# Loading a ring of product rows straight from SBUF, four rows at a time, with the products on half of TensorE's rows

## The chip, the cores and the metric

The kernel runs on one core of a Trainium2 chip. The metric is the device time of one execution in microseconds. Beside it stands one execution that the hardware profiler took, with its trace.

## The reference

Two graph layers work on 6250 nodes with 160 features (64 scalars, 32 vectors of 3) and on 100,000 edges, which are sorted by their target `dst`. Each layer is followed by a residual sum and a layer norm. The change concerns layer 0 alone, whose messages are a tensor product of the features of the node at `col` (that is `dst`) with the edge's 32 attributes:

```python
xs, xv = _split(x, MUL0_N, MUL1_N)
es, ev = _split(e, MUL0_E, MUL1_E)
s1 = jnp.einsum('ea,eb,abc->ec', xs, es, W1) * (1.0 / np.sqrt(MUL0_N * MUL0_E))
s2 = jnp.einsum('eai,ebi,abc->ec', xv, ev, W2) * (1.0 / (np.sqrt(3.0) * np.sqrt(MUL1_N * MUL1_E)))
v1 = jnp.einsum('ea,ebi,abc->eci', xs, ev, W3) * (1.0 / np.sqrt(MUL0_N * MUL1_E))
v2 = jnp.einsum('eai,eb,abc->eci', xv, es, W4) * (1.0 / np.sqrt(MUL1_N * MUL0_E))
...
messages = tp @ Wm + bm
agg = jax.ops.segment_sum(messages, row, num_segments=N_NODES)
upd = jnp.concatenate([node_features, agg], axis=-1) @ Wu + bu
return node_features + upd
```

The messages are summed by `row` (that is `src`), for which the edges are not sorted.

## The kernel before

The kernel has three stages, one after the other: the front stage (`front_phase`), layer 0's node stage (`layer0`), and layer 1 (`layer1_edges`, `layer1_nodes`). Only the front stage's order of work changes.

**Product table.** For each of 49 blocks of 128 nodes the front stage multiplies the nodes' features with the weights. A node gets 32 rows of 160 numbers (one row for each edge attribute): a block's table `g` has 128 partitions (nodes) of 32 x 160 numbers, 20,480 bytes a partition. Two tables alternate. The table is made in six units a block (`unit`, lines 482 to 497). The first four are matmuls of 128 rows by 512 columns (L492); the last two have two matmuls of 256 columns each (L495, L496). Their left side is one of four copies of x (`x_alone`), in which only 32 or 64 of 128 rows hold features and the rest are zero, so that one weight tile `wa` or `wb` of 128 rows serves all. ScalarE copies each unit from PSUM to `g` (`take_unit`, L591 to L598).

**Over DRAM into the ring.** When a block's table is full, ScalarE's queue stores it to `products` in DRAM (L602), and `load_unit` (L610, L612) loads it back in another layout: four nodes make a quad, and a quad's 4 x 32 rows of 160 numbers lie over the 128 partitions of the ring, `quad_ring`. A unit of the ring is 16 quads, half a block; there are 98 units, and the ring has room for five. As a window of four quads can cross the ring's end, the first three quads of each unit that lands in place 0 are loaded a second time behind the end (L612).

**Spreading the edges.** The 784 tiles of 128 edges go in 392 pairs and 196 batches (four tiles). For a batch SP loads the ids (`id_rows`, one row of 1 KB, L420) and the features (`front_work`, 32 rows of 2 KB, L421). ScalarE copies the features to all four quarters of the partitions (`spread_features`, L620, three copies). VectorE builds four matrices a batch that hold an edge's attributes at its node's place in the window (`build`, L807 three times, L810 twice), from node ids that TensorE spreads over the partitions with a one-row matmul (`spread_ids`, L517). TensorE multiplies them with the ring's quads (`expand`, L540 and L545: seven matmuls a pair). ScalarE copies the messages out (`copy_pair`, L629, L631), and GpSimd scatters them to `placed` in DRAM by `src` (L459).

**The order.** Each engine's order is written out. TensorE takes eight pairs a block, and between them the six units of the block three ahead (`produce`). At every fourth pair it waits for the ring's unit two further on. ScalarE copies pairs and units in the same order and issues ring loads at every fourth pair. SP issues, in order: a batch's two loads, when the batch three before it is built; at the third of a block's four batches x for a later block (L410 to L413); once a block, in the first half, the clearing of part of `placed` (L424); and one late weight load (L445). GpSimd issues nothing but the scatters.

At the very start SP issues four loads: `src_int` (128 rows), the edges' targets `grid` (49 rows of 8 KB, named `front_work`, L320), `next_first` (49 rows of 4 bytes, L321) and `src_col` (128 rows, L323).

A slow path in `layer0`, taken only when the edges do not fit the fast path's room, reads the table `products` from DRAM by row. These inputs don't take it.

Of the kernel before, what the change touches and what calls it, by code (L numbers as in the profile page):

```python
# [146 lines left out]
def build_program(nc, t, out):  # L147
    ctx = ExitStack()
    with ctx:
# [48 lines left out]
        v.src_col = sb("src_col", [P, TILES])  # L198
        v.dst_col = sb("dst_col", [P, TILES])
        v.src_int = sb("src_int", [P, TILES], I32)  # L200
        v.dst_int = sb("dst_int", [P, TILES], I32)
# [21 lines left out]
def front_phase(nc, t, v):  # L223

    with ExitStack() as local:
# [14 lines left out]
        RING = 5  # L240
# [12 lines left out]
        tile_first = v.src_col[:].bitcast(I32)  # L253
# [3 lines left out]
        message = sb("message", [P, TILE_RING, RW])  # L257
        slots_now = [sb(f"slots_now{g}", [P, SET], I32) for g in range(SLOT_SETS)]
        wa, wb = sb("w_first", [P, 512]), sb("w_second", [P, 256])
        alone = [[sb(f"x_alone{k}{m}", [P, P]) for m in range(4)] for k in range(2)]  # L260
# [35 lines left out]
        g_out = [sem(f"g_out{k}") for k in range(2)]  # L296
# [17 lines left out]

        with nc.Block() as block:

            @block.sync
            def _(sp):
                sp.dma_start(v.src_int[:], t["src_cols"]).then_inc(first_loads, 16)
# [35 lines left out]
            def _(act):  # L355
                act.dma_start(wa[0:S, :], t["w1"]).then_inc(first_loads, 16)
                act.dma_start(wb[0:S, :], t["w3"]).then_inc(first_loads, 16)
                for i in range(2):
                    act.dma_start(wa[64 + 32 * i:96 + 32 * i, :], t["w2"]).then_inc(first_loads, 16)
                    act.dma_start(wb[64 + 32 * i:96 + 32 * i, :], t["w4"]).then_inc(first_loads, 16)  # L360

            @block.vector
            def _(dve):
                for k in range(2):
                    for m in range(4):
                        dve.memset(alone[k][m][:], 0.0)
# [9 lines left out]
                dve.wait_ge(first_loads, 16 * 7)  # L376
                dve.tensor_scalar(bucket_int, v.src_int[:], 7, None, ALU.logical_shift_right).then_inc(apart, 1)
                dve.tensor_scalar(local_int, v.src_int[:], P - 1, None, ALU.bitwise_and).then_inc(apart, 1)
                for weight, k in ((wa[0:S, :], K1), (wa[S:P, :], K2), (wb[0:S, :], K3), (wb[S:P, :], K4)):
                    dve.tensor_scalar(weight, weight, k, None, ALU.mult)  # L380
# [8 lines left out]
                      (v.dst_int[:], t["dst_cols"]), (v.a_col[:], t["a_cols"]),  # L389
# [11 lines left out]
        with nc.Block() as block:  # L401

            @block.sync
            def _(sp):
                def load_x(b):
# [65 lines left out]
            def _(pe):  # L471
# [10 lines left out]
                def unit(b, j):  # L482
# [3 lines left out]
                    xs, into = alone[b % 2], p_unit[n % 2]  # L486
                    if j == 0:
                        pe.wait_ge(x_in[b % 2], b // 2 * 64 + 64)
# [1530 lines left out]
```

## Time and profile before

| what | value |
|---|---|
| median of 3 runs | 3060.84 us (3046.12 to 3082.78) |
| the profiled execution | 3059.22 us |
| its span, first to last instruction | 3057.5 us |
| TensorE busy in the span | 2577.7 us (84%) |
| VectorE, ScalarE, GpSimd busy | 1884.2, 1083.2, 1581.2 us |
| DMA | 558.63 MB, mean 183 GB/s |

How to read it: PE is TensorE, PEld its weight loads, DVE VectorE, ACT ScalarE, POOL GpSimd, SP the engine that only issues DMAs. The busy time of an engine is the time in which one of its instructions ran; SPq and ACTq stand for a DMA issue on that engine's queue. L492 is line 492 of the kernel before. Queue q1 is SP's, q10 ScalarE's, q0 GpSimd's. A share of DMA is a share of the time of 16 DMA engines. Float32 matmuls stand twice in the trace, one record for each half.

### The profile page before, as it was taken

What the parts mean: (1) busy time and instruction counts of PE and PEld (TensorE: products, weight loads), DVE (VectorE), ACT (ScalarE), POOL (GpSimd) and SP (SyncE); (2) the same over time, 40 slices, a digit from 0 to 9 for tenths busy, and PEclk for the clock granted to TensorE, in tenths of its full rate; (3) what the DMA queues carried; (4) which work ended last, traced back from release to release, by engine and by line L of the source; (5) the groups of instructions that cost most, each with busy time, mean ns of one, the idle gap of its engine ahead of it and who ended that gap; (6) DMA issues with size and microseconds to landing.
All of it is one profiled execution on the core that took longest, in us unless ns stands there. A gap on an engine that the chain in (4) does not pass through costs nothing. (4 is left out here: it accounts for less than half of the span.)

```text
span 3057.5 us, 51473 instructions
## 1 busy us (share of the span) xinstructions
PE 2577.7 (84%) x15408; PEld 2275.3 (74%) x15408; DVE 1884.2 (62%) x5414; ACT 1083.2 (35%) x2570; POOL 1581.2 (52%) x1670
## 2 busy tenths in 40 slices
PE   4998999999899998859999678887888787888787
PEld 2777777777777777759999568777777787777776
DVE  7676666666666676527777445555555555556555
ACT  3555555555555555512222112222122212222221
POOL 1566566656656666530101356655566556555553
PEclk8999999999999999979999788888888878888888
DMA  6898898988888887747888522223222222223221
GB/s 212 287 304 293 299 306 293 304 292 277 277 275 266 270 285 260 240 151 252 283 278 293 169 63 67 68 65 77 63 68 69 62 77 66 67 69 78 64 66 51
DMA packets 416998, 558.63 MB, mean 183 GB/s; under 512 B 73394, under 2 KB 354849, under 8 KB 404134
## 3 DMA queue, kind: packets, MB, share of 16 engines
q10 hardware_dynamic: 217680, 262.22, 25.7%
q0 software_dynamic: 78640, 139.64, 15.9%
q1 hardware_dynamic: 120406, 153.35, 15.9%
q8 instruction: 145, 2.38, 0.3%
q14 instruction: 127, 1.03, 0.1%
HBM read 326.92 MB, written 228.11 MB: 182 GB/s over the span
## 5 line engine op out<-in xcount | busy, mean ns | idle before, releaser
L459 POOL DMA_INDIRECT placed<-message,slots_now x784 | 770.4, 983 | 539.9 <-ACT message L631 318.3
L1494 POOL DMA_INDIRECT f_y<-y_table,b_rec x782 | 770.5, 985 | 538.4 <-DVE f_msg L1573 306.4
L540 PEld LDWEIGHTS g_bank<-quad_ring,front_work 128*128 128x128 f32 x4704 | 674.2, 194 | 192.6 <-issue 189.4
L540 PE MATMUL g_bank<-quad_ring,front_work 128*128 x4704 | 751.9, 310 | 76.6 <-issue 51.1
L807 DVE SCALAR_TENSOR_TENSOR front_work<-g_bank,quarter_node,front_work 128x512 f32<-128x512 f32 x588 | 404.7, 744 | 161.0 <-issue 75.8
L1693 PE MATMUL e_bank<-f_msg,f_hot 128*126 128x160 f32 x1564 | 357.1, 332 | 172.3 <-DVE f_msg L1573 137.3
L1693 PEld LDWEIGHTS e_bank<-f_msg,f_hot 128*126 128x126 f32 x1564 | 274.7, 210 | 198.5 <-DVE f_msg L1573 155.1
L1688 PE MATMUL e_bank<-f_msg,f_hot 128*126 128x160 f32 x1564 | 379.6, 326 | 33.8 <-DVE f_msg L1573 18.9
L1774 ACT COPY block_sums<-e_bank 126x320 f32<-126x320 f32 x196 | 83.5, 426 | 834.5 <-PE e_bank L1688 402.1
L620 ACT COPY front_work<-front_work 32x512 f32<-32x512 f32 x588 | 362.4, 616 | 19.3 <-issue 9.6
L1677 PE MATMUL e_bank<-fc,b_hidden 100*128 100x192 f32 x1564 | 349.6, 345 | 16.8 <-issue 16.1
L1561 DVE TENSOR_TENSOR e_bank<-e_bank,own 128x6 f32<-128x6 f32 x195 | 33.5, 172 | 494.1 <-remote 316.9
L631 ACT COPY message<-g_bank 128x320 f32<-128x320 f32 x392 | 168.1, 432 | 461.5 <-PE g_bank L545 245.2
L1688 PEld LDWEIGHTS e_bank<-f_msg,f_hot 128*126 128x126 f32 x1564 | 290.8, 210 | 41.3 <-issue 37.9
L1677 PEld LDWEIGHTS e_bank<-fc,b_hidden 100*128 100x128 f32 x1564 | 288.5, 204 | 35.5 <-issue 28.8
L1171 PE MATMUL z_bank<-big,work 128*128 128x161 f32 x1764 | 255.2, 303 | 20.6 <-DVE work L1086 20.3
L1549 DVE SCALAR_TENSOR_TENSOR f_hot<-count_row,b_column,b_rec 128x168 f32<-128x168 f32 x782 | 271.2, 388 | 0.4 <-issue 0.3
L1171 PEld LDWEIGHTS z_bank<-big,work 128*128 128x128 f32 x1764 | 246.2, 191 | 20.9 <-DVE work L1086 20.4
L1573 DVE TENSOR_TENSOR f_msg<-e_bank,f_y 128x192 f32<-128x192 f32 x782 | 238.8, 346 | 0.0
L492 PE MATMUL g_bank<-w_first,x_alone 128*128 128x512 f32 x392 | 205.4, 610 | 22.8 <-DMA x_alone<-in_x_t 17.7
L1570 DVE TENSOR_TENSOR f_msg<-e_bank,f_y 128x256 f32<-128x256 f32 x391 | 163.1, 417 | 64.2 <-remote 45.3
L1052 POOL DMA_DIRECT2D length_parts<-work x48 | 25.7, 542 | 331.1 <-ACT work L1266 331.0
(251 smaller groups left out, 3283.4 us busy)
## 6 DMA issues: line engine op xcount, KB each, us to landing
products<-g ACTq DMA_DIRECT2D x49, 2560.0 KB
quad_ring<-products ACTq DMA_DIRECT2D x98, 1280.0 KB
big<-placed SPq DMA_DIRECT2D x49, 1458.0 KB, 7.2
b_lengths<-length_parts SPq DMA_DIRECT2D x294, 60.0 KB
placed<-zeros SPq DMA_DIRECT2D x24, 648.0 KB
front_work<-in_e_t SPq DMA_DIRECT2D x196, 64.0 KB
placed<-message,slots_now POOLq DMA_INDIRECT x784
f_y<-y_table,b_rec POOLq DMA_INDIRECT x782
```

Of the source, the lines that this page charges most:

```text
L459: pool.indirect_dma_start(v.placed[:, :], bass.IndirectOffsetOnAxis(slots_now[tile // SET % SLOT_SETS][:, tile % SET:tile % SET + 1], 0), ...
L492: last = pe.matmul(into[:], xs[j][:], wa[:], start=True, stop=True)
L540: pe.matmul(bank_now[:, n * D:n * D + D], spread[batch % SPREADS][:, j, q * P:q * P + P], ring[:, bass.ds(slot + j, 1), :].rearrange("p a ...
L620: last = act.copy(features[h][32 * n:32 * n + 32, :, :], features[h][0:32, :, :])
L807: dve.scalar_tensor_tensor(spread[batch % SPREADS][:, j, :], p_node[h % 2][:], v.quarter_node[:, j:j + 1], flat, ALU.is_equal, ALU.mult)
L1171: last = pe.matmul(p_agg[k % 2], hot[k % 2][:, j, :], placed_rows[k][:, j, 0:MW], start=(j == 0), stop=(j == ROWS - 1))
L1494: pool.indirect_dma_start(f_y[:, at, :], None, v.y_table[:, :], bass.IndirectOffsetOnAxis(b_rec[d % LOAD_RING][:, b % LOADED, 2 * c + n, 0 ...
L1549: dve.scalar_tensor_tensor(f_hot[:, r, :, :], v.count_row[:, 0:SUB].unsqueeze(1).broadcast_to([P, 4, SUB]), b_column[b % COLUMNS][:, j:j + 1],
L1573: last = dve.tensor_tensor(f_msg[:, r + n, :, S:D].rearrange("p g (i c) -> p g i c", i=3), w[:, n, 128:192].rearrange("p (g c) -> p g c", ...
L1677: last = pe.matmul(p_rad[pair % 3][:, 192 * n:192 * n + 192], b_hidden[b % HIDDEN_RING][:, 2 * c + n, :], v.fc2[:], start=True, stop=True)
L1688: return pe.matmul(p_acc[b % 2][0:3 * SUB, D:MSG], f_hot[:, r, 1:4, :].rearrange("p s n -> p (s n)"), f_msg[:, r, 1, :], start=(c == 0 and ...
L1693: return pe.matmul(p_acc[b % 2][0:3 * SUB, 0:D], f_hot[:, r, 0:3, :].rearrange("p s n -> p (s n)"), f_msg[:, r, 0, :], start=False, stop=F ...
```

## The change

The table no longer goes over DRAM. SP loads each quad by a DMA of its own from four partitions of `g` to 128 partitions of the ring (`load_quads`): 16 a unit, and three more where the ring begins again. The ring has six units instead of five. A unit's loads wait until the block's table is copied and until the pairs that read the ring's old unit are done. ScalarE's stores, loads and waits for them are gone; before it writes a table again, ScalarE waits for the quads that were loaded from it two blocks ago.

x comes in two loads a block: rows 0 to 95, and 128 rows of a new array with the other features. The products use rows 0 to 63 or 64 to 127 of the array (`first`, `rest`, upper or lower), with a third weight tile `wc` for the upper half, and TensorE and ScalarE take the units in pairs. The ring's space comes from index columns that are now loaded only in the slow paths; these also make the table `products` themselves (some 80 lines of the diff, not shown). `block_bases` moves from the loop to VectorE's start.

```diff
-        RING = 5
+        RING = 6
...
-        alone = [[sb(f"x_alone{k}{m}", [P, P]) for m in range(4)] for k in range(2)]
+        parts = [[sb(f"x_parts{k}{m}", [P, P]) for m in range(2)] for k in range(2)]
...
+        def landed(u):
+
+            return 16 * (u // RING + 1) * (UNIT + (WRAP if u % RING == 0 else 0))
...
+                act.dma_start(wc[0:V, 0:512], t["w2"]).then_inc(first_loads, 16)
+                act.dma_start(wc[0:V, 512:768], t["w4"]).then_inc(first_loads, 16)
...
-                    one, two, three, four = alone[b % 2]
-                    sp.dma_start(one[0:64, :], t["x_t"][0:64, at]).then_inc(x_in[b % 2], 16)
-                    sp.dma_start(two[64:96, :], t["x_t"][64:96, at]).then_inc(x_in[b % 2], 16)
-                    sp.dma_start(three[96:128, :], t["x_t"][96:128, at]).then_inc(x_in[b % 2], 16)
-                    sp.dma_start(four[64:96, :], t["x_t"][128:160, at]).then_inc(x_in[b % 2], 16)
+                    sp.dma_start(parts[b % 2][0][0:96, :], t["x_t"][0:96, at]).then_inc(x_in[b % 2], 16)
+                    sp.dma_start(parts[b % 2][1][:], t["x_rest_t"][:, at]).then_inc(x_in[b % 2], 16)
...
+                def load_quads(u):
+                    if u >= UNITS:
+                        return
+                    b, at, into = u // 2, u % RING * UNIT, quads_in[u % RING]
+                    sp.wait_ge(units_taken, b * PARTS6 + PARTS6)
+                    if u >= RING:
+                        sp.wait_ge(expanded, (u - RING + 2) * (CHUNK // 4))
+                    of_quad = lambda n: g[b % 2][4 * (u % 2 * UNIT + n):4 * (u % 2 * UNIT + n) + 4, :, :]
+                    for n in range(UNIT):
+                        sp.dma_start(ring[:, at + n, :], of_quad(n)).then_inc(into, 16)
+                    for n in range(WRAP if u % RING == 0 else 0):
+                        sp.dma_start(ring[:, RING_QUADS + n, :], of_quad(n)).then_inc(into, 16)
+
-                for b in range(2):
+                for b in range(3):
                     load_x(b)
-                load_x(2)
+                for u in range(4):
+                    load_quads(u)
                 sp.wait_ge(tables_out, 32)
                 for batch in range(4):
                     load_batch(batch)
+                load_quads(4)
                 load_x(3)
...
+                        if h % 2:
+                            load_quads(2 * c + 5 + h // 2)
...
-                    if j < 4:
-                        last = pe.matmul(into[:], xs[j][:], wa[:], start=True, stop=True)
+                    if j == 0:
+                        last = pe.matmul(into[:], first[upper, :], wa[upper, :], start=True, stop=True)
+                    elif j == 1:
+                        last = pe.matmul(into[:], first[lower, :], wa[lower, :], start=True, stop=True)
+                    elif j == 2:
+                        last = pe.matmul(into[:], rest[upper, :], wc[:, 0:512], start=True, stop=True)
+                    elif j == 3:
+                        last = pe.matmul(into[:], rest[lower, :], wa[lower, :], start=True, stop=True)
+                    elif j == 4:
+                        pe.matmul(into[:, 0:256], first[upper, :], wb[upper, :], start=True, stop=True)
+                        last = pe.matmul(into[:, 256:512], rest[upper, :], wc[:, 512:768], start=True, stop=True)
                     else:
-                        m = 2 * (j - 4)
-                        pe.matmul(into[:, 0:256], xs[m][:], wb[:], start=True, stop=True)
-                        last = pe.matmul(into[:, 256:512], xs[m + 1][:], wb[:], start=True, stop=True)
+                        pe.matmul(into[:, 0:256], first[lower, :], wb[lower, :], start=True, stop=True)
+                        last = pe.matmul(into[:, 256:512], rest[lower, :], wb[lower, :], start=True, stop=True)
...
-                    if k < PARTS6:
+                    if k % 2 and k < PARTS6:
+                        unit(i + LEAD, k - 1)
                         unit(i + LEAD, k)
...
                     if j == 0 and b >= 2:
-                        act.wait_ge(g_out[b % 2], b // 2 * 16)
+                        for u in range(2 * b - 4, 2 * b - 2):
+                            act.wait_ge(quads_in[u % RING], landed(u))
...
-                    if j == PARTS6 - 1:
-                        act.wait_ge(units_taken, n + 1)
-                        act.dma_start(v.products[b * P:b * P + P, :], into[:].rearrange("p b d -> p (b d)")).then_inc(g_out[b % 2], 16)
...
-                    act.wait_ge(g_out[b % 2], b // 2 * 16 + 16)
-                    quads = v.products.rearrange("(g n) (b c) -> (n b) g c", n=4, b=NB)
-                    act.dma_start(ring[:, at:at + UNIT, :], quads[:, u * UNIT:u * UNIT + UNIT, :]).then_inc(quads_in[u % RING], 16)
-                    if u % RING == 0:
-                        act.dma_start(ring[:, RING_QUADS:, :], quads[:, u * UNIT:u * UNIT + WRAP, :]).then_inc(quads_in[0], 16)
...
-                    if k % 4 == 3:
-                        load_unit(i * 2 + k // 4 + 4)
```

## Rows read from the trace of the kernel before

**Rows 1.** Stretch; busy PE, PEld, DVE, ACT, POOL; clock, DMA share, GB/s.
```profile
65.00:1328.00 1263.00, 1153.48 (x6600) 931.96 (x6600) 832.08 (x1856) 713.26 (x1626) 763.13 (x777) 0.98 0.84 276
```

**Rows 2.** The ring's instructions: duration ns min/median/max, first and last start us.
```profile
L540 PE MATMUL g_bank<-quad_ring,front_work x4704: 296/299/636, 65.9 to 1327.9; 128*128 x196
```

**Rows 3.** Groups by line, TensorE, 65 to 1328 us: busy us, mean ns, idle before.
```profile
L540 PE MATMUL g_bank<-quad_ring,front_work 128*128 x4704 | 751.9, 310 | 76.6 <-issue 51.1 <-DMA quad_ring<-products 13.0 <-ACT message L631 9.2
```

**Rows 4.** DMA queues, 66 to 1328 us: packets, MB, share of 16 engines.
```profile
q10 hardware_dynamic: 208381, 248.55, 59.3%
q0 software_dynamic: 37220, 64.40, 15.7%
q1 hardware_dynamic: 28584, 33.78, 8.3%
```

**Rows 5.** DMA queues and issues, 0 to 14 us.
```profile
q1 hardware_dynamic: 400, 1.20, 32.8%
...
front_work<-in_dst_rows SPq DMA_DIRECT2D x1, 392.0 KB
...
next_first<-in_dst_flat SPq DMA_DIRECT2D x1, 0.2 KB
```

**Rows 6.** DMA queues and issues, 1290 to 1320 us.
```profile
q1 hardware_dynamic: 50, 0.07, 1.1%
...
front_work<-in_e_t SPq DMA_DIRECT2D x1, 64.0 KB
id_rows<-near_rows SPq DMA_DIRECT2D x1, 1.0 KB
```

**Rows 7.** Timeline of SP, 0 to 4 us: start, us, what.
```profile
1.69 0.32 SPq L321 DMA_DIRECT2D next_first<-in_dst_flat  x1
```

**Rows 8.** DMA queues, 7.4 to 8.1 us.
```profile
q1 hardware_dynamic: 56, 0.04, 22.0%
```

**Rows 9.** DMA queues, 625 to 633 us.
```profile
q10 hardware_dynamic: 1878, 1.19, 50.5%
```

**Rows 10.** DMA queues, 636 to 641 us.
```profile
q10 hardware_dynamic: 96, 1.97, 94.2%
```

**Rows 11.** Issues that touch the table in DRAM: duration ns, first and last start.
```profile
L610 ACTq DMA_DIRECT2D quad_ring<-products x98: 366/366/7662, 35.7 to 1282.0; - x98
L602 ACTq DMA_DIRECT2D products<-g x49: 338/338/382, 27.0 to 1256.0; - x49
L612 ACTq DMA_DIRECT2D quad_ring<-products x20: 1374/3878/8142, 36.2 to 1261.0; - x20
```

**Rows 12.** Issues of 128 rows of 640 bytes: duration ns, first and last start.
```profile
L972 SPq DMA_DIRECT2D n_x<-in_x x49: 328/432/1682, 1350.3 to 1703.1; - x49
```

**Rows 13.** Groups by line, ScalarE and VectorE, 65 to 1328 us.
```profile
L620 ACT COPY front_work<-front_work 32x512 f32<-32x512 f32 x580 | 357.5, 616 | 10.6 <-issue 1.0 <-DMA front_work<-in_e_t 0.4
L631 ACT COPY message<-g_bank 128x320 f32<-128x320 f32 x390 | 167.3, 432 | 453.5 <-PE g_bank L545 245.2 <-remote 185.6 <-issue 21.3
...
L807 DVE SCALAR_TENSOR_TENSOR front_work<-g_bank,quarter_node,front_work 128x512 f32<-128x512 f32 x585 | 402.6, 744 | 147.7 <-issue 75.8 <-PE g_bank L545 29.3 <-remote 29.0
```

**Rows 14.** Timeline of TensorE, 600 to 628 us: start, us, what.
```profile
608.46 0.43 PE L545 MATMUL g_bank<-quad_ring,front_work 128*128 x2
608.83 0.38 PE L517 MATMUL g_bank<-id_rows,ones 1*128 1x512 bf16 x1
...
614.74 0.43 PE L545 MATMUL g_bank<-quad_ring,front_work 128*128 x2
615.01 1.02 PE L492 MATMUL g_bank<-w_first,x_alone 128*128 128x512 f32 x2
615.96 0.39 PE L517 MATMUL g_bank<-id_rows,ones 1*128 1x512 bf16 x1
...
625.36 0.59 PE L495 MATMUL g_bank<-w_second,x_alone 128*128 128x256 f32 x2
...
626.23 1.79 PE L540 MATMUL g_bank<-quad_ring,front_work 128*128 x12
```

More of the change, by code:

```diff
@@ L364, in _ @@
                 for k in range(2):
-                    for m in range(4):
-                        dve.memset(alone[k][m][:], 0.0)
+                    dve.memset(parts[k][0][96:P, :], 0.0)
+                dve.memset(wc[V:S, :], 0.0)
                 dve.memset(zeros[:], 0.0)
@@ L525, in expand @@
                         for u in range(2):
-                            pe.wait_ge(quads_in[u], 32 if u == 0 else 16)
+                            pe.wait_ge(quads_in[u], landed(u))
                     if k % 4 == 0:
@@ L529, in expand @@
                         if u < UNITS:
-                            pe.wait_ge(quads_in[u % RING], (u // RING + 1) * (32 if u % RING == 0 else 16))
+                            pe.wait_ge(quads_in[u % RING], landed(u))
                     if pair % 2 == 1:
@@ L590, in take_unit @@
                     if j < 4:
-                        last = act.copy(into[:, 8 * j:8 * j + 8, 0:S], full[:].rearrange("p (b c) -> p b c", c=S))
+                        m = (0, 1, 3, 2)[j]
+                        last = act.copy(into[:, 8 * m:8 * m + 8, 0:S], full[:].rearrange("p (b c) -> p b c", c=S))
                     elif j == 4:
@@ L992, in slow_sync @@
             def slow_sync(sp):
+                sp.dma_start(src_int[:], t["src_cols"]).then_inc(weights_in, 16)
+                sp.dma_start(dst_int[:], t["dst_cols"]).then_inc(weights_in, 16)
                 sp.wait_ge(zeroed, quads_before + 1)
+                sp.dma_start(wa[0:S, :], t["w1"]).then_inc(weights_in, 16)
+                sp.dma_start(wb[0:S, :], t["w3"]).then_inc(weights_in, 16)
+                for m in range(2):
+                    sp.dma_start(wa[S + V * m:S + V * m + V, :], t["w2"]).then_inc(weights_in, 16)
+                    sp.dma_start(wb[S + V * m:S + V * m + V, :], t["w4"]).then_inc(weights_in, 16)
+                sp.dma_start(wc[0:V, 0:512], t["w2"]).then_inc(weights_in, 16)
+                sp.dma_start(wc[0:V, 512:768], t["w4"]).then_inc(weights_in, 16)
+                with sp.Fori(0, FAST_BLOCKS) as i:
+                    at = bass.ds(i * P, P)
+                    sp.dma_start(x_first[0:96, :], t["x_t"][0:96, at]).then_inc(x_in, 16)
+                    sp.dma_start(x_rest, t["x_rest_t"][:, at]).then_inc(x_in, 16)
+                    sp.wait_ge(table_taken, i + 1)
+                    sp.sem_inc(passed, 1)
+                    sp.dma_start(v.products[at, :], made.rearrange("p b d -> p (b d)")).then_inc(table_out, 16)
+                    sp.wait_ge(table_out, i * 16 + 16)
+                    sp.sem_inc(passed, 1)
                 for r in range(COPIES):
@@ L1290, in slow_scalar @@
             def slow_scalar(act):
+                with act.Fori(0, FAST_BLOCKS) as i:
+                    act.wait_ge(table_full, i + 1)
+                    for j in range(4):
+                        act.copy(made[:, 8 * j:8 * j + 8, 0:S], bank[j][:].rearrange("p (b c) -> p b c", c=S))
+                    four, five = [bank[k][:].rearrange("p (h b c) -> p h b c", h=2, c=V) for k in (4, 5)]
+                    for c in range(3):
+                        act.copy(made[:, 8 + 8 * c:16 + 8 * c, S + V * c:S + V * c + V], four[:, 0, :, :])
+                    act.copy(made[:, 0:8, S + 2 * V:D], four[:, 1, :, :])
+                    for c in range(2):
+                        last = act.copy(made[:, 0:8, S + V * c:S + V * c + V], five[:, c, :, :])
+                    last.then_inc(table_taken, 1)
                 with act.Fori(0, TILES // U) as i:
@@ L1371, in layer1_edges @@
         placed = v.sem("e_placed", local)
+        indices_in, indices_ready = carried, placed
         short_in = v.sem("e_short_in", local)
```

102 lines of the change are left out of this document (65 added, 37 removed).

## The prediction

> **What bounds the kernel now.** I read the busy time by stage first, because the change lies in one stage, the front stage that spreads the edges. It takes 1263 us of the span, from the first to the last of the ring's matmuls [rows 1, 2]. In it two things are nearly full: TensorE is busy 1153 us, and the 16 DMA engines are busy 84% of the time in the mean over all of them. The lines of TensorE then say which is the last wait: the ring's matmuls (L540) stood idle 76.6 us in all, and only 13.0 us of that was for ring loads [rows 3]. So TensorE ends this stage, and DMA stands close behind. The DMA queues of the stage split the second figure: ScalarE's queue (q10), which has the table's stores and the ring's loads, takes 59.3% of all 16 engines, all else about 24% [rows 4]. The change takes the first of these away and puts something else in its place, so the sum is made on DMA engines, one by one, not on TensorE alone.
>
> **Part 1: the ring's new loads, and how many engines carry one.** Gone are 49 stores of 2560 KB, 98 loads of 1280 KB and 20 of 240 KB. New are 98 units of 16 quads and 17 units' first 3 quads once more: 1568 + 51 = 1619 loads of 80 KB, each from 4 SBUF rows of g (20,480 bytes in a row) to 128 rows of the ring (640 bytes each), all on SP's queue.
>
> On how many engines does such a load run? The trace tells it by its packets. Each load closes with one 4-byte packet per engine that took part. In the first 14 us SP issued four loads, of 128, 49, 49 and 128 rows, and its queue carried 400 packets [rows 5]. The data are 128+49+49+128 = 354, so 46 close the loads: 16+7+7+16 fits, four times 16 would be 64. Near the end of the stage one load of 32 rows and one of a single row make 50 packets [rows 6]: 32+1 of data and 16+1 to close. So rows are dealt out in equal shares: 128 or 32 rows over 16 engines, 49 over 7, one over 1. A load that starts from 4 rows can then go over 4. And the same ones each time? The second 49-row load (next_first, 4 bytes a row) was issued at 1.69 us [rows 7]; between 7.4 and 8.1 us SP's queue still had 56 packets in only 0.04 MB [rows 8], and 0.04 MB hold at most five of the other 49-row load's 8 KB rows, so the small packets ran only then, as if behind that load on the same seven engines. I take it that all 1619 loads run on the same four engines.
>
> The Trainium skill's page "DMA: Bandwidth & Descriptors" (section "Why a DMA increments its semaphore by 16 and not by 1") goes further than these rows, none of which has unequal row counts at its two ends: the number of engines must divide the slowest dimension of both sides, and SP's loads take the lowest-numbered ones. By that rule it is four engines, always the same four, as taken here.
>
> What one engine needs for a quad: a quarter, 32 pieces of 640 bytes and the closing packet. In 8 us in which q10 carried ring loads alone, 1878 packets took 50.5% of 16 engines [rows 9]: 0.505 x 8 x 16 / 1878 = 34.4 ns a packet, of the same 640 bytes, though from DRAM. 33 x 34.4 ns = 1.135 us a quad. The lower end: if each engine reads its 20,480 bytes as one piece, the table's stores are the row, 96 packets in 94.2% of 5 us on 16 engines [rows 10], 785 ns each. I take 1.135 us, since the ring's side is cut into 640 bytes.
>
> The sum, for each of those four engines: 1619 x 1.135 = 1838 us. To this comes what they carry of the rest, which goes over all 16: (15.7 + 8.3)% of 1262 us = 303 us [rows 4]. Together 2141 us. The first quad can go when the first block's table is copied, where the first store was issued, at 27.0 us [rows 11]. After the last load 12 of 392 pairs are left; the last load now is issued at 1282.0 us, lands some 8 us later, and the matmuls end near 1328 [rows 2, 11]: 38 us. The stage then ends at 27 + 2141 + 38 = 2206 us instead of 1328, 878 us later. TensorE's 1153 us lie beside this, since the ring of six units lets two units load ahead.
>
> **Part 2: what SP issues.** Per block SP issued 8 loads for batches, 4 for x and one or two more; now 33 more, less 2 of x. A load of 80 KB in 128 rows costs it 0.43 us at the median [rows 12]. If only that counted, 33 x 0.43 = 14.2 us of a block's 1262/49 = 25.8 us: hidden. But an issue that finds the queue full waits: the 240 KB load sent right behind one of 1280 KB held ScalarE's queue for 3.9 us at the median [rows 11]. SP will so be held for most of a unit's loads, and what is behind it is late: ids and features of the next batches, x, the clears. A late batch must still be spread by ScalarE (3 x 0.62 us) and built by VectorE (three matrices of 0.744 and two of a quarter the columns, counted as one more) before the ring's matmuls can use it [rows 13]: 1.85 + 2.98 = 4.8 us, once a unit at worst, 98 x 4.8 = 470 us. I take 0, because two units are on their way meanwhile, and keep 470 for the upper end.
>
> **Part 3: the products on half the rows.** Six units a block in three pairs; halves of different rows may run beside each other. Now a unit of 512 columns keeps TensorE 0.95 us (615.01 to 615.96), a unit of two halves of 256 columns 0.87 us (625.36 to 626.23) [rows 14]: 4 x 0.95 + 2 x 0.87 = 5.5 us a block. Side by side in full that is 2.75 us less; if only the second pass of one meets the first of the other, a quarter, 1.4 us. Against it stand changes between whole and half rows. Before the one-row matmul L517 the matmuls ahead of it take 0.37 us to the next start (608.46 to 608.83), before L492 only 0.27 (614.74 to 615.01): 0.1 us lost, and I take as much behind it; six times a block, 0.6 us. Net 0.8 to 2.1 us, times 46 blocks in the loop 37 to 97 us. While the loads bind, it is worth 0.
>
> **Part 4: the rest.** ScalarE loses its DMA issues (98 x 0.37 + 49 x 0.34 + 20 x 3.9 = 131 us [rows 11]); it sat idle far longer than that before the copies of the messages [rows 13], so 0. x comes in two loads of 96 and 128 rows instead of four of 32 and 64: 32 KB more a block, 2 KB an engine, 0.1 us. VectorE's start changes by a few operations of 0.1 to 1 us; 3 us either way, beside the first loads. The slow path is not run. Sum of part 4: 0.
>
> **The time.** The profiled execution took 3059.2 us (span 3057.5), the median of the runs is 3060.8, so the two can be set equal. 3059 + 878 = 3937, say 3940 us. Own range: with 785 ns a quad 1271 + 303 + 65 = 1639, that is +311, 3370 us; with late batches 3940 + 470 = 4410; if the four engines hold each other up at one quad's four rows so that half of the quads take twice as long, 0.5 x 1838 = 919 more, 4860.
>
> **Rivals.**
> First, the reads of one quad share one way out of SBUF, and the four engines stay in step. In favour: four neighbouring rows, all engines on the same quad. Against: an engine that gets ahead reads other rows and is then alone. No row here reads from four rows. In the stores 16 engines read 16 different groups of rows at 785 ns each [rows 10]; shared by four, a quad takes 3.14 us, 1619 x 3.14 = 5084 us, and the kernel some 7180 us.
> The Trainium skill's page "SBUF — State Buffer" (section "Door 1: The DMA port swizzle") says that partitions 0 to 3 share one port and gives 27.6 GB/s for them. By that figure 1619 x 81,920 bytes would take an estimated 4805 us; no run here shows it.
>
> Second, on the other side: the loads do spread over all 16 engines, because the split goes by the ring's 128 rows or because another four are taken each time. Then 1619 x 128 pieces are what the ring's loads are now, the 49 stores are gone, DMA falls to about half, and TensorE's part 3 shows, with the 13.0 us of waits for loads: 50 to 110 us faster, about 2980 us. It decides if more than about seven engines take part (1838 x 4/7 + 303 = 1353, what the stage has now). Against it: [rows 5, 6, 8].
>
> Third, as the second, but SP's issues or the late batches eat what TensorE gains: about 3060, no change.
>
> **Chances.** Four engines bind, 3370 to 4860: 0.80. One way out of SBUF: 0.06. Spread over 16, faster: 0.12. No change: 0.02. A measurement tells about 1% from no change (the runs lie within 0.7% of their median). Slower by over 1%: 0.86, within: 0.02, faster: 0.12. Range 3350 to 4850, which leaves out the other three.
>
> **What would show it.** In the front stage the DMA share falls to near (4 + 12 x 303/2141)/16 = 0.36, at (133 + 64 + 34) MB / 2179 us = 106 GB/s, while TensorE's ring matmuls wait mostly for ring loads; SP's queue has some 132 packets a quad (144 if 16 engines took part); SP's issues of quads are long; ScalarE's idle time grows; the last ring matmul comes near 2200 us; the two later stages keep their length. A DMA share that stays even over 16 engines, or ring matmuls that wait for nothing, would prove it wrong.

## The result, and the profile after

The changed kernel takes 5205 us in the median of 10 runs, against 3067 us for the kernel before beside it: ratio 1.698, 95% interval 1.694 to 1.703. The prediction was slower, 3940 us, with a range of 3350 to 4850. The direction was right; the size lies beyond the range.

**Where the time went.** The same ring matmuls as in [rows 2], then the two issues of quads, in the kernel after (columns as there):

```profile
L566 PE MATMUL g_bank<-quad_ring,front_work x4704: 296/299/636, 156.6 to 3478.7; 128*128 x196
L435 SPq DMA_DIRECT2D quad_ring<-g x1568: 529/1792/3703, 26.9 to 3425.7; - x196
L437 SPq DMA_DIRECT2D quad_ring<-g x51: 1202/1772/2271, 54.8 to 3392.7; - x51
```

The front stage, from the first to the last ring matmul, lasts 3322 us where it lasted 1262. It also starts 91 us later (156.6 for 65.9): SP issues the quads of the first four units ahead of the first batches, and the first ids go out at 145.05 us. All that comes after the stage is as long as before: from 3500 us to the end there is the work that stood in the last 1707 us before, 8722 matmuls in either. Windows of the kernel after (columns as in [rows 1]), the front stage first, then the last window of the kernel before:

```profile
156.00:3479.00 3323.00, 1267.49 (x6601) 1064.60 (x6601) 841.83 (x1843) 701.62 (x1626) 755.31 (x778) 0.67 0.28 69
3500.00:5208.00 1708.00, 1394.19 (x8722) 1324.75 (x8722) 1002.62 (x3430) 348.84 (x903) 801.47 (x844) 0.89 0.39 113
```

```profile
1350.00:3057.00 1707.00, 1396.24 (x8722) 1329.11 (x8722) 1003.86 (x3438) 350.19 (x903) 804.23 (x845) 0.89 0.39 114
```

In the stage the DMA engines are busy 28% and move 69 GB/s; 84% and 276 GB/s in [rows 1]. TensorE's granted clock is 0.67 there, between its levels of 1.2 and 2.4 GHz; it was 0.98 in [rows 1]. That goes with the waiting: TensorE is busy 1267 us of 3323 here, and was busy 1153 of 1263.

A middle stretch shows the pace. DMA queues and issues, 600 to 1200 us, kernel after:

```profile
q1 hardware_dynamic: 43918, 32.39, 23.2%
...
quad_ring<-g SPq DMA_DIRECT2D x281, 80.0 KB
```

281 quads in 600 us are 2.14 us a quad, all told; the prediction had 1.135 us, and 2141 / 1619 = 1.32 us with what else the engines carry. And DMA queues and issues, 1030 to 1050 us, while SP's queue carried hardly anything but quads:

```profile
q1 hardware_dynamic: 1372, 0.85, 19.9%
q0 software_dynamic: 315, 0.54, 8.2%
...
quad_ring<-g SPq DMA_DIRECT2D x11, 80.0 KB
```

0.85 MB in 1372 packets are 620 bytes a packet. A quad of 81,920 bytes in 128 pieces and four closing packets has 620.6; with sixteen closing packets it would be 569. So a quad runs on four engines, as predicted. Its packets took 0.199 x 16 x 20 / 1372 = 46 ns each, where [rows 9] gave 34.4, and they fill 0.199 x 16 = 3.2 engines out of four; what the scatters (q0) take of these four is not known.

**Who waits.** Waits in the front stage, kernel after (engine, line, for what: us in total, times, longest), and then SP's own:

```profile
POOL placed L475 <- ACT message L647: 2515.0, 209, 131.9
ACT front_work L636 <- DMA front_work<-in_e_t: 2090.0, 93, 30.8
PEld g_bank L543 <- DMA front_work<-in_e_t: 2061.0, 93, 28.1
PE g_bank L543 <- DMA front_work<-in_e_t: 2012.4, 93, 27.3
...
SPq L419 <- DVE front_work L820: 10.5, 2, 6.0
```

No wait of any size is for a quad. ScalarE and TensorE wait for features and ids, some 93 times, up to 31 us. SP's timeline says why (start, us, line, what):

```profile
1023.48 0.32 SPq L420 DMA_DIRECT2D front_work<-in_e_t  x1
1023.90 29.99 SPq L435 DMA_DIRECT2D quad_ring<-g  x16
1053.94 0.47 SPq L419 DMA_DIRECT2D id_rows<-near_rows  x1
1054.44 1.38 SPq L420 DMA_DIRECT2D front_work<-in_e_t  x1
```

SP waits for another engine 10.5 us in all; it is held for 30 us in the issues of one unit's 16 quads, and the next batch's features are issued behind them. The ring has its quads when they come: its matmuls never wait for them. So the last wait names the features, and what makes them late is the quads.

### The profile page after: what moved, and what is told of

The parts are those of the page before. It is cut to its first block and busy times, and to the rows that moved or that the text cites. A ratio compares the mean times of both kernels' runs of the same rounds, so it can differ in the third digit from the quotient of the medians.

```text
span 5208.4 us, 52915 instructions
## 1 busy us (share of the span) xinstructions
PE 2690.7 (52%) x15408; PEld 2403.6 (46%) x15408; DVE 1896.8 (36%) x5409; ACT 1070.0 (21%) x2570; POOL 1569.7 (30%) x1670
## 5 line engine op out<-in xcount | busy, mean ns | idle before, releaser
L543 PE MATMUL g_bank<-id_rows,ones 1*128 1x512 bf16 x196 | 96.4, 492 | 2067.4 <-DMA front_work<-in_e_t 2062.6
L543 PEld LDWEIGHTS g_bank<-id_rows,ones 1*128 1x128 bf16 x196 | 18.6, 95 | 2169.8 <-DMA front_work<-in_e_t 2111.8
L566 PE MATMUL g_bank<-quad_ring,front_work 128*128 x4704 | 923.2, 357 | 14.6 <-issue 13.1
L566 PEld LDWEIGHTS g_bank<-quad_ring,front_work 128*128 128x128 f32 x4704 | 841.8, 235 | 83.2 <-issue 82.4
L807 DVE COPY slots_now<-slot 128x8 int32<-128x8 int32 x98 | 16.9, 173 | 1869.7 <-ACT message L647 1869.7
L571 PE MATMUL g_bank<-quad_ring,front_work 128*128 x784 | 192.7, 331 | 3.4 <-issue 3.2
```

The source lines that it names most:

```text
L566: pe.matmul(bank_now[:, n * D:n * D + D], spread[batch % SPREADS][:, j, q * P:q * P + P], ring[:, bass.ds(slot + j, 1), :].rearrange("p a ...
L571: pe.matmul(bank_now[:, bass.ds(column, D)], spread[batch % SPREADS][:, WINDOW - 1, m * P:m * P + P], ring[:, bass.ds(slot, 1), :].rearran ...
```

## The experiments

Ratios are to the kernel before on the same chip.

**Is it where a quad is read from?** In e1_quads_dram the table goes to DRAM as before, and SP loads each quad from there, 128 rows to 128 rows:

```diff
-of_quad = lambda n: g[b % 2][4 * (u % 2 * UNIT + n):4 * (u % 2 * UNIT + n) + 4, :, :]
+quads = v.products.rearrange("(g n) (b c) -> (n b) g c", n=4, b=NB)
+of_quad = lambda n: quads[:, u * UNIT + n, :]
```

> The changed kernel, but ScalarE stores each table to DRAM again and SP loads each quad from there: the same 1619 loads of 80 KB on the same queue, now from 128 rows to 128 rows instead of from 4. If the four rows at the source are the cause (four engines carry a load), the loads go over 16 engines: 144 packets a load instead of 132, an issue costs SP about 0.43 us instead of 1.8, and the kernel is back near 3000 us (2930 to 3100). If it is the number of loads, or their issue on SP by itself, an issue stays at 1.8 us and the kernel near 5200 us.

3402 us, ratio 1.101 (1.097 to 1.105). An issue takes 432 ns at the median, the price of [rows 12]. So some 1800 of the 2140 us lost come from reading four SBUF rows at a time. Some 300 us come from elsewhere: the time lies above the 2930 to 3100 us that the text had for this case.

**Which rows of SBUF.** Three kernels lay a quad's four nodes on other rows of `g`: eight apart (e2_spread), two apart (e5_two_apart), 32 apart (e15_far_apart). Only the order of x's columns and the rows that a load names change; here eight apart:

```diff
+first_of = lambda n: (u % 2 * UNIT + n) // 8 * 32 + n % 8
-of_quad = lambda n: g[b % 2][4 * (u % 2 * UNIT + n):4 * (u % 2 * UNIT + n) + 4, :, :]
+of_quad = lambda n: g[b % 2][first_of(n):first_of(n) + 25:8, :, :]
```

> The changed kernel with the nodes of a table in another order (x is loaded with its columns permuted), so that a quad's four rows lie 8 partitions apart in SBUF instead of next to each other; still four rows a load, by SP. If the 49 ns of a 640-byte packet (34 in the kernel before) come from four engines that read one group of neighbouring partitions, a packet falls to about 34 ns, an issue from 1.8 to about 1.3 us, and the kernel to 4200 to 4500 us. If a source in SBUF is slow by itself, or SP's issue is the bound, nothing changes: 5150 to 5250 us.

> The changed kernel, but the four rows of a quad lie two rows apart in the SBUF tile (rows 0, 2, 4, 6 of a group of eight), not next to each other; the columns of x are set out on the host so that the result is the same. In the run with rows eight apart the time fell from 5205 to 3588 us. Theory A, the cost lies in a group of eight rows that shares one way out: rows 0, 2, 4 and 6 share it still, so nothing is gained, 5100 to 5300 us, the 640-byte pieces stay near 49 ns and SP's issue near 1.8 us. Theory B, the cost lies in rows directly next to each other: as with eight apart, 3550 to 3700 us. Theory C, the distance of rows counts by degrees: in between, 4200 to 4700 us.

> The changed kernel, but the four rows of a quad lie 32 apart in the SBUF tile (rows n, n+32, n+64 and n+96); the columns of x are set out on the host so that the result is the same. Rows next to each other took 2.14 us a quad, two apart 1.62, eight apart 1.09. Theory A, distance decides: at least as good as eight apart, 1.06 to 1.1 us a quad, 3550 to 3600 us. Theory B, rows belong to ways out by a fixed table in which a row and the one 32 further lie on the same way: the four rows use two ways, like rows two apart, 1.5 to 1.7 us a quad, 4300 to 4500 us. The Trainium skill's page "SBUF — State Buffer" (section "Door 1: The DMA port swizzle") has such a table: four neighbouring partitions share a port, 32 further is the same port again, 64 further another one. By it neighbouring rows have one port, rows two apart two, rows eight apart four and rows 32 apart two.

In e5_two_apart the columns of x were in another order than the loads assume, so the ring's places hold other nodes' pieces; the amount of work is the same.

| a quad's rows | us | ratio (95%) | quads in 600 to 1200 us | us a quad |
|---|---|---|---|---|
| next to each other (the change) | 5205 | 1.698 (1.694 to 1.703) | 281 | 2.14 |
| 32 apart | 4698 | 1.532 (1.527 to 1.538) | 330 | 1.82 |
| 2 apart | 4405 | 1.422 (1.417 to 1.427) | 370 | 1.62 |
| 8 apart | 3588 | 1.161 (1.157 to 1.164) | 549 | 1.09 |

Rows eight apart gained more than any theory had given them, and e5_two_apart came out as its theory C had it; but e15_far_apart, slower than two apart, shows that the order is not one of distance. The issues of quads in the three, in this table's order from the second line (columns as above); 32 apart:

```profile
L436 SPq DMA_DIRECT2D quad_ring<-g x1568: 522/1584/2518, 26.5 to 2908.1; - x196
```

two apart:

```profile
L436 SPq DMA_DIRECT2D quad_ring<-g x1568: 529/1397/2542, 26.2 to 2604.7; - x196
```

eight apart:

```profile
L436 SPq DMA_DIRECT2D quad_ring<-g x1568: 529/844/1986, 26.7 to 1776.7; - x196
```

1619 loads of 81,920 bytes between the first and the last issue are 39 GB/s with rows next to each other, 46, 51, and 76 GB/s with rows eight apart.

At the start the DMA engines carry hardly anything but quads, and a quad shows its own price. SP's timeline in the change, then with rows eight apart (start, us, line, what), and the DMA queue of the change, 65 to 140 us:

```profile
60.15 84.85 SPq L435 DMA_DIRECT2D quad_ring<-g  x48
```

```profile
42.13 43.59 SPq L436 DMA_DIRECT2D quad_ring<-g  x48
```

```profile
q1 hardware_dynamic: 5585, 3.47, 21.8%
```

That is 1.77 us a quad with rows next to each other and 0.91 with rows eight apart; two apart it was 1.25, 32 apart 1.46. So most of the difference is there without features, scatters or their order. The four engines are not full even then: 0.218 x 16 = 3.5.

Theory A of the last run, distance, falls. Of its theory B, a fixed table, the order is borne out but not the size: 1.82 us and 4698 us lie above its 1.5 to 1.7 and 4300 to 4500. By the Trainium skill's page "SBUF — State Buffer" (section "Door 1: The DMA port swizzle") rows next to each other use one port, 32 or two apart two, eight apart four, and the four runs stand in that order. The section's 27.6 GB/s for one port is not tested here: the 39 GB/s are of many loads in flight, and the next quad's rows lie on another port by that table. Why 32 apart is slower than two apart, both with two ports by that table, is open. So it is shown that the rows decide; that ports do it is a reading that fits the order.

**Are they the same four engines each time?** With rows eight apart 33 packets of about 32 ns on each of four engines make 1.06 us, near the 1.09 us of the table. Three kernels test that. e12_two_queues, rows eight apart, has every other quad issued from ScalarE's queue:

```diff
-for n in range(UNIT):
+for n in range(0, UNIT, 2):
     sp.dma_start(ring[:, at + n, :], of_quad(n)).then_inc(into, 16)
...
+for n in range(1, UNIT, 2):
+    act.dma_start(ring[:, at + n, :], g[b % 2][first_of(n):first_of(n) + 25:8, :, :]).then_inc(into, 16)
```

> The rows of a quad eight apart, and every other quad of a unit issued from ACT's queue, the others from SP's. With one queue a quad took 1.09 us and the time was 3588 us. Theory A, loads of four rows run on the same four engines whichever queue they come from: 1.05 to 1.1 us a quad still, 3550 to 3650 us. Theory B, each queue has its own four: 0.55 us a quad, the stage falls to 1350 to 1450 us and the time to 3100 to 3300 us. Theory C, ACT is held at its own issues as SP was, and its copies come late: above 3650 us.

3623 us, ratio 1.169 (1.163 to 1.175), against 1.161 with one queue. Queues and issues of this run, 600 to 1200 us:

```profile
q10 hardware_dynamic: 33822, 20.99, 11.1%
...
quad_ring<-g SPq DMA_DIRECT2D x274, 80.0 KB
quad_ring<-g ACTq DMA_DIRECT2D x256, 80.0 KB
```

530 quads in 600 us, 1.13 us each: two queues together do no more than one. q10 has nothing but quads here: 0.111 x 16 x 600 / 33,822 = 31.5 ns a packet. ScalarE is held at its issues here as SP is, so the start, 45 to 80 us, with quads alone under way, is the cleaner row; first two queues, then e2_spread's one:

```profile
q1 hardware_dynamic: 2763, 1.71, 15.4%
q10 hardware_dynamic: 2316, 1.44, 13.0%
```

```profile
q1 hardware_dynamic: 5081, 3.15, 28.4%
```

5079 packets and 5081: the loads of both queues share four engines. A packet takes no longer than the 34.4 ns from DRAM in [rows 9], so with these rows nothing points to SBUF's side as the limit. (28.4% of 16 are 4.5 engines' time on four engines: the packets of one engine overlap in part, and a quad needs 0.91 us, less than 33 x 32 ns.)

e9_sixteen_rows and e10_sixteen_apart take sixteen rows a load, first neighbours, then rows eight apart. A load fills four places of the ring with 640-byte pieces of other nodes, so the sums are other ones and the amount of work is the same; here rows eight apart:

```diff
-for n in range(UNIT):
-    sp.dma_start(ring[:, at + n, :], of_quad(n)).then_inc(into, 16)
+for n in range(4):
+    sp.dma_start(ring[:, at + n:at + n + 13:4, :], g[b % 2][u % 2 * 4 + n:u % 2 * 4 + n + 121:8, :, :]).then_inc(into, 16)
```

> The changed kernel, but a load takes sixteen rows that lie next to each other to four places of the ring (every fourth place of a unit), four loads a unit for sixteen; the bytes and their 640-byte pieces are the same. The places then hold pieces of other nodes, so sums of other values come out; the amount of work is the same. With rows next to each other a quad took 2.14 us, which is 80 KB of one group of eight rows. Theory A, eight neighbouring rows share one way out of SBUF: two groups at a time, so some 1.07 us a quad, a stage of about 1730 us and 3550 to 3700 us. Theory B, the four engines alone bind, neighbours matter only because four engines read them: sixteen engines, 0.3 us a quad, the stage is bound by TensorE as before, 3080 to 3200 us. Theory C, the engines stay four whatever the rows: 5000 us and more.

> As the run with sixteen rows a load, but the sixteen rows lie eight apart, one in each group of eight; again the places hold pieces of other nodes, with the same amount of work. Theories A and B both: every way out and every engine is used, at most 0.3 us a quad, 3080 to 3180 us, near the kernel before with half products alone (1.003 times before). Theory C, the engines stay four: 3550 to 3600 us, as with four rows eight apart. Theory D, what SP issues and the waits of the moved loads cost is still there: 3250 to 3450 us.

Neighbours: 3420 us, 1.104 (1.097 to 1.111). Eight apart: 3272 us, 1.058 (1.052 to 1.064). The ring matmuls of the first, then of the second:

```profile
L566 PE MATMUL g_bank<-quad_ring,front_work x4704: 296/299/636, 77.9 to 1671.1; 128*128 x196
```

```profile
L566 PE MATMUL g_bank<-quad_ring,front_work x4704: 296/299/636, 70.3 to 1519.4; 128*128 x196
```

The stage falls to 1593 and 1449 us, so more rows a load do bring more engines: theory C falls in both. For neighbours, theory A had 3550 to 3700 and theory B 3080 to 3200; it lies between. Neighbours lose 148 us to rows eight apart, so which rows are read still counts there, but less than one way out for eight rows would make it. For rows eight apart, the time lies in the range of theory D (what SP's order costs remains), and "near the kernel before" is wrong.

**The order on SP's queue.** e3_features_act (the change), e6_spread_features (rows eight apart), e11_dram_features (quads from DRAM) and e13_sixteen_features (sixteen rows eight apart) take ids and features off SP's queue:

```diff
-sp.dma_start(id_rows[h][:], v.near_rows[:, edges]).then_inc(edges_in[h], 16)
+act.dma_start(id_rows[h][:], v.near_rows[:, edges]).then_inc(edges_in[h], 16)
...
-spread_features(pair // 2 + 4)
+load_batch(pair // 2 + 4)
+spread_features(pair // 2 + 3)
```

> The changed kernel with the batches' ids and features loaded by ScalarE's queue instead of SP's, so that they no longer stand behind the quads (ScalarE spreads three batches ahead instead of four). If the order on SP's queue is what makes them late, and lateness adds to the loads' own time, the stage shrinks to what the quads need by themselves, 1619 x 1.8 us = 2914 us and some, and the kernel to about 4650 to 4750 us. If the four engines are the bound whatever waits for them, the quads become the last wait instead and the kernel stays within 3% of 5205 us.

> The rows of a quad eight apart and the loads of ids and features on ACT's queue, the two edits together. With the rows apart alone the stage took 1729 us and ACT still waited 293 us for features behind the quads on SP's queue. Theory A, the order on SP's queue costs what is left: the quads' issues alone are 1619 x 0.84 = 1360 us, the stage falls to about 1440 us and the time to 3250 to 3350 us. Theory B, the four engines or SP's issues bind also with the rows apart, and only the name of the last wait changes, as it did with rows next to each other (3.5% gained there): 3450 to 3560 us, with matmuls that now wait for the ring or for x.

> The changed kernel with each quad loaded from the table in DRAM, as in the run that took 3402 us, and the loads of ids and features on ACT's queue. Theory A, SP's in-order queue makes the 300 us that were left (features behind quads that wait for the table): 3120 to 3220 us. Theory B, 1619 issues of 0.43 us and more on SP, or the later start of the quads' loads, bind and only the waits' names change: 3340 to 3420 us, with matmuls waiting for the ring. Theory C, ACT, now with two more issues a batch, delays the messages: above 3402 us.

> Sixteen rows a load, eight apart (the places hold pieces of other nodes, the amount of work is the same), and the loads of ids and features on ACT's queue. Without the second edit the time was 3272 us, with 177 us of SP waiting for products of the ring and 172 us of ACT waiting for features behind them. Theory A, the order on SP's queue makes the rest: 3090 to 3160 us. Theory B, the ring's loads are late by themselves, or ACT's issues cost as much: 3220 to 3300 us, with matmuls that wait for the ring, for x or for ids.

| where | without | with |
|---|---|---|
| the change | 1.698 | 1.626 (1.620 to 1.631) |
| rows eight apart | 1.161 | 1.148 (1.144 to 1.152) |
| quads from DRAM | 1.101 | 1.070 (1.065 to 1.075) |
| sixteen rows eight apart | 1.058 | 1.038 (1.033 to 1.043) |

In the first two little is gained: the waits change their names, and the four engines bind as before. (5023 us for the change is 3.5% less, just beyond the 3% of that theory and far above the 4650 to 4750 of the other.) Waits of e3_features_act, 300 to 1500 us:

```profile
PE g_bank L496 <- DMA x_parts<-in_x_rest_t: 464.7, 18, 27.8
...
PE g_bank L552 <- DMA quad_ring<-g: 250.7, 18, 21.5
```

In the last two the order had a price, but not all of the rest: 3272 came down to 3180 us, where theory A had 3090 to 3160, and 3402 to 3309, where it had 3120 to 3220. e14_units_sp puts the order alone into the kernel before: its whole-unit loads from DRAM go to SP's queue, with the change's wait for TensorE to be done with the ring's old unit (`expanded`):

```diff
-act.wait_ge(g_out[b % 2], b // 2 * 16 + 16)
+sp.wait_ge(g_out[b % 2], b // 2 * 16 + 16)
+if u >= RING:
+    sp.wait_ge(expanded, (u - RING + 2) * (CHUNK // 4))
-act.dma_start(ring[:, at:at + UNIT, :], quads[:, u * UNIT:u * UNIT + UNIT, :]).then_inc(quads_in[u % RING], 16)
+sp.dma_start(ring[:, at:at + UNIT, :], quads[:, u * UNIT:u * UNIT + UNIT, :]).then_inc(quads_in[u % RING], 16)
```

> The kernel before, its ring still filled from DRAM by one load a unit, but these loads on SP's queue with the wait for products that the changed kernel has there, at the same distance. Theory A, features and ids behind waiting loads cost by themselves what was left with sixteen rows apart: ratio 1.04 to 1.07, and ACT or TensorE wait for features 150 us or more. Theory B, the order costs nothing as long as the loads are short: ratio 0.99 to 1.01, and the rest of the run with sixteen rows apart comes from the loads' own time.

3258 us, ratio 1.061 (1.057 to 1.066). Its waits, 300 to 1400 us, SP's own last:

```profile
ACT front_work L625 <- DMA front_work<-in_e_t: 216.7, 36, 10.6
...
SPq L433 <- PE g_bank L560: 503.1, 69, 15.9
```

There is no quad and no SBUF read in this kernel, and the features are late all the same. SP waited 503 us for TensorE to leave the ring's old unit. Theory A holds: loads that wait so, in a queue that also carries the features, cost 6% by themselves.

**The half-row products alone.** e4_half_products, e7_half_odd and e8_half_single are the kernel before with them: in pairs, in pairs that ScalarE empties in the step in which they are made, and one at a time.

```diff
 def take(i, k):
-    if k < PARTS6:
-        take_unit(i + LEAD, k)
+    if k % 2 and k < PARTS6:
+        take_unit(i + LEAD, k - 1)
+        take_unit(i + LEAD, k)
```

> The kernel before with one part of the change alone: the products on half of the rows, taken in pairs, and x in two loads; the table still goes over DRAM. If the halves run side by side in full, TensorE has 2.75 us a block less, less 0.6 us for changes between whole and half rows: up to 97 us faster, 2960 to 3010 us, as far as the DMA engines (84% busy) allow. If they don't overlap, or if TensorE isn't what ends the stage, 3040 to 3080 us.

> The kernel before with half-row products in pairs, where ACT empties the pair in the same step in which TensorE makes it, not one step ahead of it. The version in which ACT waits one step ahead was 0.7% slower than before, with 124 us of ACT waiting for the pair. Theory A, these waits cost it what the half products save (1.4 to 2.75 us a block, 67 to 135 us in all): 2950 to 3030 us, ratio 0.96 to 0.99, and ACT's wait for the pair under 40 us. Theory B, the windowed products of the ring bind and units cost nothing at the margin: ratio 0.995 to 1.005. Theory C, both PSUM banks are taken by one pair, so TensorE waits for ACT now in place of the reverse: ratio 1.00 to 1.02.

> The kernel before with half-row products one at a time, one unit a step as in the kernel before; so no two halves run together, only the two quarter products of a unit can. Theory A, the pairing costs what it saves: ratio 0.99 to 1.00. Theory B, x in two loads for four, and rows that are not multiplied, give or take nothing by themselves: ratio 0.995 to 1.005. Theory C, half-row products one at a time take TensorE longer, since the array's row groups have to be switched at each: ratio 1.01 to 1.03.

1.007 (1.005 to 1.010), 1.003 (1.001 to 1.005) and 1.003 (1.001 to 1.006): a few tenths of a per cent slower in every form, and e4's 3114 us lies above both ranges of its text. The halves do run side by side. TensorE's timeline of e4_half_products (start, us, line):

```profile
617.51 0.69 PE L493 MATMUL g_bank<-w_first,x_parts 64*128 64x512 f32 x1
617.52 0.69 PE L495 MATMUL g_bank<-w_first,x_parts 64*128 64x512 f32 x1
618.04 0.59 PE L493 MATMUL g_bank<-w_first,x_parts 64*128 64x512 f32 x1
618.05 0.59 PE L495 MATMUL g_bank<-w_first,x_parts 64*128 64x512 f32 x1
618.57 0.38 PE L526 MATMUL g_bank<-id_rows,ones 1*128 1x512 bf16 x1
```

Two units of 512 columns in 1.06 us, where [rows 14] has 0.95 us for one. e7_half_odd also removed ScalarE's waits for the pair, as its theory A wanted: ScalarE sat idle 196 us before that copy in e4, and 13 us here. It gained 0.4% on e4 and came to 1.003, where theory A had 0.96 to 0.99; theory B, that units cost nothing at the margin, had it. ScalarE's copy of the messages in e7_half_odd, 66 to 1328 us, then its copy of a unit (busy us, mean ns, idle before), and that stretch as a window, of e7_half_odd and of e8_half_single:

```profile
L642 ACT COPY message<-g_bank 128x320 f32<-128x320 f32 x378 | 152.6, 429 | 468.5 <-remote 249.0 <-PE g_bank L554 195.2 <-issue 24.1
L602 ACT COPY g<-g_bank 128x512 f32<-128x512 f32 x184 | 99.4, 589 | 13.3 <-remote 5.7 <-issue 5.6
```

```profile
66.00:1328.00 1262.00, 1077.65 (x6419) 881.84 (x6420) 821.88 (x1835) 701.44 (x1602) 744.28 (x753) 0.96 0.84 276
```

```profile
66.00:1328.00 1262.00, 1192.68 (x6524) 906.49 (x6525) 832.78 (x1857) 714.43 (x1624) 754.22 (x766) 0.99 0.84 278
```

These two ran on the same chip and took the same time, 3107 us (3111 and 3090 us in the profiled executions). With the halves in pairs TensorE is busy 1078 us of these 1262, with one at a time 1193, and the pairs get no more done: 6419 matmuls for 6524. So TensorE's busy time was not what set this stage's length; the copies of messages still wait as in [rows 13]. The granted clock is lower with pairs, 0.96 for 0.99, which takes back part of the gain. The DMA engines are as busy in both as in [rows 1], 84%, and no run separates them from the order of the engines' work here. What sets the pace is not settled.

## Why the prediction was right and where it failed

- Part 1, four engines a load, the same four each time: right. 620 bytes a packet, two queues no faster than one, and sixteen rows a load that lift the limit all show it.
- Part 1, the time of a quad: this step failed. 34.4 ns a packet came from ring loads that read DRAM. For pieces read out of SBUF in rows that lie eight apart it was good enough (31.5 ns); with four neighbouring rows it was 46 ns, and the engines stood idle part of the time as well. A quad took 1.77 us with nothing beside it and 2.14 us all told, where the sum had 1.135 and 1.32. The text named the mechanism as a rival, one way out of SBUF, and gave it 6%, with "an engine that gets ahead reads other rows and is then alone" against it. Rows next to each other at 2.14 us a quad and rows eight apart at 1.09 show that it matters which rows are read, as that rival needs. The 3.14 us that the rival had for it was too much: its 785 ns was one engine's read with fifteen others at work, which is 26 GB/s, and these loads moved 39. So the time lies between the forecast's 3940 and the rival's 7180, and of the 2140 us lost 1617 hang on which rows a quad's nodes lie in (5205 less 3588).
- Part 1, the 303 us for the engines' other traffic: too small for the change, near with rows eight apart. From the first issue to the last the change needed 3399 us, of which 1619 x 1.77 = 2866 are quads and 533 all else, the order on SP's queue included. Rows eight apart needed 1750, of which 1619 x 0.91 = 1473 are quads and 277 all else. With these rows the sum would have forecast too long a time, 2141 us, as 1.135 us is too much there. The 27 us ahead of the first quad were right (26.9 us); the 38 us behind the last were 53.
- Part 2: "SP will be held" was right (1792 ns an issue), "late batches 0" was wrong. With sixteen rows a load, the order on SP's queue is worth 2% (e10 to e13), and alone in the kernel before 6%. Its price there lies inside the 470 us kept for the upper end.
- Part 3: worth 0 while the loads bind, which can't be read off the result. The gain of 37 to 97 us without that bind isn't there: the halves do run side by side, and two units of 512 columns save 0.84 us of the 0.95 forecast; the step from TensorE's busy time to the stage's time was wrong. That the ring matmuls stood idle only 76.6 us did not make TensorE the bound.
- Part 4: 0, and the later stages unchanged: right.
- Of the signs named, the share of DMA (28% for 36%) and 69 GB/s (for 106) follow the longer stage. "Ring matmuls wait mostly for ring loads" was wrong: SP's queue issues in order and hands the quads' delay to the features. The ring matmuls stood idle 15 us in the whole stage, which the text would have taken as a disproof, and the four engines bound all the same.

Of the sixteen rows eight apart with features on the other queue 3.8% is left over the kernel before, a few tenths of it from the half-row products. That rest is open, as are the idle parts of the four engines with neighbouring rows. No variant here beats the kernel before.

## What to carry to other kernels

Price a DMA by the side that has few rows: here four rows gave four engines, sixteen gave more, and which rows they are decided how fast these could read (0.91 to 1.77 us for the same bytes). A piece's time from a transfer between other memories may not fit: 34.4 ns from DRAM were 46 ns from neighbouring rows. And before a load that waits, or is held, goes onto a queue, look at what is behind it: the wait in the profile will name that, not the load.

## What the runs showed that I had not expected

- A quad's rows 32 apart cost 1.82 us, two apart 1.62 and eight apart 1.09: farther is not better.
- Two float32 matmuls on the two halves of the array's rows ran beside each other almost in full, 1.06 us for two units where one takes 0.95; and it gained no time.
- On one chip, with the same time, TensorE was 115 us less busy with the halves in pairs than with one at a time, and the granted clock of the stretch was 0.96 for 0.99. Over twelve runs of each it was 0.914 to 0.923 and 0.925 to 0.931 for the whole kernel. The ring's matmuls took 318 ns in the mean with pairs, and 309 without; first e7_half_odd, then e8_half_single:

```profile
L549 PE MATMUL g_bank<-quad_ring,front_work 128*128 x4551 | 755.2, 318 | 105.7 <-issue 76.3 <-ACT message L642 21.4 <-DMA quad_ring<-products 6.7
```

```profile
L549 PE MATMUL g_bank<-quad_ring,front_work 128*128 x4638 | 738.9, 309 | 43.7 <-issue 35.8 <-ACT message L641 6.2 <-DMA quad_ring<-products 1.3
```
